# Order of the first loads in a conditioned mixture-of-experts kernel: x tiles, expert numbers, bias rows

### What does this kernel compute?

```python
Wg = W[id]; bg = b[id]                                # x (4,256,256), W (16,256,256), id (4,)
h = jnp.einsum('bsi,bio->bso', x, Wg) + bg[:, None, :]
xf = h.reshape(-1, 256)
y = swiglu(xf, sw1, sw2, sw3)                         # 352 shared hidden units
scores = softmax(xf @ gate_w); weights, indices = top_k(scores, 2)
cw = zeros((1024, 8)).at[arange(1024)[:, None], indices].add(weights)
for e in range(8):
    y = y + cw[:, e:e+1] * swiglu(xf, rw1[e], rw2[e], rw3[e])      # 176 hidden units each
out = x + y
```

### Which lines change?

SyncE issues x tiles 2 and 3 first; then it reads all four numbers in one load of several registers, and issues condition tiles 0 and 3. ScalarE issues condition tile 1 ahead of the bias rows, no longer behind them. GpSimd and ScalarE read their single number through the same new function.

```diff
-        def condition_in(queue, engine, b):
-
-            expert = engine.value_load(ids[0:1, b:b + 1], min_val=0, max_val=NE - 1)
+        def experts_by(engine_type, first, last):
+
+            _, experts = nc.values_load_multi_w_load_instructions(ids[0:1, first:last], engines=(engine_type,),
+                                                                  min_val=0, max_val=NE - 1)
+            return experts
+
+        def condition_in(queue, b, expert):
+
             queue.dma_start(cw_raw[:, b].unsqueeze(1),
                             cond_w_tiled[bass.ds(expert, 1)].rearrange("e p k o -> p e k o")).then_inc(cw_in[b], 16)
...
         @block.sync
         def _(sp):
-            condition_in(sp, nc.sync, 0)
             sp.dma_start(x_sb[:, 2], x_tiled[2]).then_inc(x_in[2], 16)
-            condition_in(sp, nc.sync, 3)
             sp.dma_start(x_sb[:, 3], x_tiled[3]).then_inc(x_in[3], 16)
+            expert_0, _, _, expert_3 = experts_by(mybir.EngineType.SP, 0, B)
+            condition_in(sp, 0, expert_0)
+            condition_in(sp, 3, expert_3)
...
-            condition_in(pool, nc.gpsimd, 2)
+            expert_2, = experts_by(mybir.EngineType.Pool, 2, 3)
+            condition_in(pool, 2, expert_2)
...
             act.dma_start(x_sb[:, 1], x_tiled[1]).then_inc(x_in[1], 16)
+            expert_1, = experts_by(mybir.EngineType.Activation, 1, 2)
+            condition_in(act, 1, expert_1)
             act.dma_start(bias_rows[:, :], cond_b).then_inc(bias_in, 16)
-            condition_in(act, nc.scalar, 1)
```

### What does the profiler show before the change?

One profiled execution on the slowest core, in us unless ns is written; L12 is line 12 of the kernel. 1 busy time (PEld: TensorE's weight loads), 2 busy tenths in 40 slices (PEclk: granted clock), 3 DMA queues, 4 the chain that ended last, 5 costly groups with the idle time before them and its releaser, 6 DMA issues.

```text
span 137.6 us, 2234 instructions
## 1 busy us (share of the span) xinstructions
PE 131.9 (96%) x757; PEld 114.7 (83%) x757; DVE 67.4 (49%) x123; ACT 55.9 (41%) x103; POOL 32.6 (24%) x40
## 2 busy tenths in 40 slices
PE   7999999999999999996999999999999999999990
PEld 5787877888988989895898898988989898898990
DVE  0037666895204647003783564625547254473662
ACT  3148835794242632410745342343432436321310
POOL 4226433130250220500235004050230503102000
PEclk9999999999999999999999999999999999999998
DMA  3799999600699999990000000000000000000034
GB/s 116 212 299 282 333 377 370 206 2 10 166 216 238 203 203 210 216 207 32 0 0 0 0 0 0 0 0 0 0 0 0 0 0 0 0 0 0 0 137 173
DMA packets 11286, 14.46 MB, mean 105 GB/s; under 512 B 1568, under 2 KB 8784, under 8 KB 11280
## 3 DMA queue, kind: packets, MB, share of 16 engines
q1 hardware_dynamic: 10576, 13.31, 36.2%
q10 hardware_dynamic: 592, 0.80, 1.8%
q0 software_dynamic: 112, 0.26, 0.8%
HBM read 13.30 MB, written 1.08 MB: 105 GB/s over the span
## 4 chain that ended last, share of the span: by engine, by line
PE 64%; DMA 18%; SPq 11%; issue 2%; DVE 2%; ACT 0%; DVEq 0%
PE bank L597 63%; DMA route_bc<-route_weights_by_expert 13%; SPq L244 7%; DMA x_sb<-in_x_dram 3%; SPq L200 3%; DMA route_weights_by_expert<-routeT 1%; SPq L201 1%; DVE gated L455 1%; DVE x_sb L554 1%; DVE g_lo L432 0%; PE bank L590 0%; DVE hidden L455 0%; PE bank L692 0%; SPq L209 0%; ACT routeT L401 0%
## 5 line engine op out<-in xcount | busy, mean ns | idle before, releaser
L269 POOL TENSOR_TENSOR w_lo<-w_raw,w_hi 128x512 fp32r<-128x512 f32 (+4 forms) x29 | 27.8, 977 | 83.9 <-ACT w_hi L345 72.5
L597 PE MATMUL bank<-hT_hi,w_hi 128*128 128x512 f32 (+2 forms) x112 | 44.0, 393 | 1.3 <-DVE gated L455 1.3
L597 PE MATMUL bank<-hT_hi,w_lo 128*128 128x512 f32 (+2 forms) x112 | 43.8, 391 | 0.0
L597 PE MATMUL bank<-hT_lo,w_hi 128*128 128x512 f32 (+2 forms) x112 | 43.6, 389 | 0.0
L455 DVE TENSOR_TENSOR gated<-silu_a,bank 128x512 f32<-128x512 f32 x22 | 15.1, 687 | 45.4 <-PE bank L597 29.0
L597 PE MATMUL bank<-w_hi,g_lo 128*128 128x256 f32 (+1 forms) x112 | 31.7, 283 | 0.0
L597 PE MATMUL bank<-w_lo,g_hi 128*128 128x256 f32 (+1 forms) x112 | 31.7, 283 | 0.0
L597 PE MATMUL bank<-w_hi,g_hi 128*128 128x256 f32 (+1 forms) x112 | 31.6, 282 | 0.0
L361 ACT CAST g_hi<-hidden 128x512 fp32r<-128x512 f32 (+1 forms) x28 | 17.3, 619 | 32.3 <-DVE hidden L464 26.0
L352 ACT ACTIVATE silu_a<-bank 128x512 f32<-128x512 f32 (+1 forms) x28 | 16.7, 597 | 26.5 <-PE bank L597 26.4
L597 PEld LDWEIGHTS bank<-hT_hi,w_hi 128*128 128x128 f32 (+2 forms) x112 | 20.9, 187 | 5.7 <-issue 1.5
(11 more groups left out here) (62 smaller groups left out, 60.8 us busy)
## 6 DMA issues: line engine op xcount, KB each, us to landing
w_raw<-in_L_ffn_rw_dram SPq DMA_DIRECT2D x8, 352.0 KB, 6.7
route_bc<-route_weights_by_expert SPq DMA_DIRECT2D x4, 512.0 KB, 10.9
w_raw<-in_L_ffn_rw_dram SPq DMA_DIRECT2D x1, 1408.0 KB, 8.8
out_dram<-x_sb SPq DMA_DIRECT2D x4, 256.0 KB, 2.0
route_bc<-route_weights_by_expert SPq DMA_DIRECT2D x2, 448.0 KB, 11.7
w_raw<-in_L_ffn_sw_dram SPq DMA_DIRECT2D x3, 256.0 KB, 4.6
route_bc<-route_weights_by_expert SPq DMA_DIRECT2D x2, 384.0 KB, 11.3
route_bc<-route_weights_by_expert SPq DMA_DIRECT2D x2, 320.0 KB, 11.8
```

Of the source, the lines that this page charges most:

```text
L269: return nc.gpsimd.tensor_tensor(out_lo, raw, hi.bitcast(F32), ALU.subtract)
L597: last = nc.tensor.matmul(dst, w, v, start=start and n == 0, stop=stop and n == len(operands) - 1)
```

### What were the times without the change?

| | |
|---|---|
| median of 3 runs | 142.59 us (138.13 to 143.67) |
| the profiled execution | 139.61 us |
| its span | 137.6 us |
| TensorE matmul busy | 131.9 us, 96% |
| weight load busy | 114.7 us, 83% |
| VectorE, ScalarE, GpSimd busy | 67.4, 55.9, 32.6 us |
| mean granted clock | 0.996 |
| moved over the span | 14.46 MB, 105 GB/s |

### What was predicted before the run?

The prediction took the kernel to be bound by TensorE, busy 96% of the span. Bias matmul 2.1 us late, less 0.27 us back at x tile 3, gave 1.8; from 142.59 it forecast 144.2 us, range 140.5 to 146.8.

### What happened to the run time?

Run time went up by 2.8%.

The changed kernel took 143.1 us, median of 10 runs (141.67 to 147.56); the kernel before, also in 10 runs, 141.41 us (138.07 to 144.72). Both kernels have slower executions among their runs, so the ratio is taken from the undisturbed ones alone: it is 1.0285, 95% interval 1.0211 to 1.0358, or about 4 us, where the medians are 1.7 us apart. The profiled spans are 140.7 us after and 137.6 us before.

A forecast was written before the change was run, and what follows sets the result against it.

The forecast's parts named there:

- Everything behind TensorE's start moves with it: TensorE's chain from x tile 3's turn on: a later start moves everything behind it, routing chain included, by the same amount.
- The bias rows are issued near 5.4 us, take 3.0 and land near 8.4, and the bias matmul starts 2.1 us late: ScalarE's bias rows, behind read and condition tile: landing near 8.4 us, TensorE standing from about 6.3, 2.1 us late.
- 2.1 less 0.27 is the whole loss: TensorE's start: 2.1 us late for bias rows, less at most 0.27 us back at x tile 3, loses 1.8 us.
- Condition tile 0 issued near 4.1 us, landed near 7.5, hidden: SyncE's read behind two x issues: tile issued near 4.1 us (3.11 before), landed near 7.5, hidden behind the bias wait.
- the prediction's cause: ScalarE's bias rows, issued after its read and condition tile, land late and make TensorE's bias matmul 2.1 us late.
- If the wider read takes one trip for each number: SyncE's read of four numbers: if so, condition tile 0 is later still and another microsecond is lost.
- The expert weights are issued 2.5 us earlier: Expert weight issues: some 2.5 us earlier, needing nothing, and perhaps slowing the bias rows by half a microsecond.
- The rival, a short read on ScalarE: ScalarE's new read takes about 1 us, bias lands near 6.4, kernel takes 142.4 us; no separate chance given.
- the sum: Whole kernel: 2.1 us late bias matmul less 0.27 us back gives 1.8 us, added to 142.59 us.

### Why was the prediction wrong in its sum and right in its direction?

**The main cause.** The change makes TensorE stand for late data in the first 9 us, and behind the waits it does its condition products at the lower of its two rates. The waits made the bias matmul 2.28 us later (8.58 instead of 6.30 us). The rate made sixteen matmuls of the condition products take 6.27 us (3.78 + 2.49) instead of 3.96 (1.99 + 1.97), 2.3 more. Together the split products began 4.65 us later, and the kernel took 1.0285 times as long (1.0211 to 1.0358). The two were separated by filler matmuls in TensorE's waits, with nothing else altered. In the changed kernel the first product then took 1.97 us and the split products began 2.07 us earlier. In the kernel before, moving the bias rows last cost 4.0% (1.7 to 6.2), and 1.3% (0.9 to 1.7) when the wait was filled.

**"Everything behind TensorE's start moves with it": right, with some given back.** The chain after the change is TensorE's from the bias matmul on. In the two profiles the split products moved by 4.65 us and the span by 3.1; of the difference 1.3 us is a wait of TensorE for the router's weights, at its first routed chunk, that the profile after does not have. Whether the change took it away is not shown, as the same wait was 2.9 us with the bias rows put back and 0.2 with more fillers.

**"The bias rows are issued near 5.4 us, take 3.0 and land near 8.4, and the bias matmul starts 2.1 us late": right in the end, partly by luck.** They were issued at 5.87 us, 0.5 later than said, took 2.57 us, 0.4 less, and landed at 8.44; the matmul was 2.28 us late.

**"2.1 less 0.27 is the whole loss": the step that failed.** It took the matmuls behind the wait at their old durations. TensorE had run from its fillers at 0.92 us with hardly a gap into the first condition product before. After, it stood 1.24 us for x tile 0, which the prediction did not foresee, and 0.91 us for the bias rows, and 2.3 us more went in the products.

That this rate is TensorE's clock is shown by one trace outright. With the bias rows alone moved last in the kernel before, the same eight matmuls took the same 3.78 us, and the granted clock in it reads 0.50, the lower of the two levels (1.2 GHz), from 8 to 14 us. In the changed kernel's trace it reads 1.00, the upper one (2.4 GHz), through the same slow product, so there the rate has to be read from the durations. (The granted clock over the span in 40 slices, that run first, the changed kernel second.)

```profile
PEclk9955999999999999999999999999999999999999
...
PEclk9999999999999999999999999999999999999999
```

A wait did not always cost the rate. In the changed kernel the rate had not yet risen when the waits came (turn of x 1 in 1.06 us). In the kernel before with the bias rows last it had risen (0.60 us) and was lost over a wait of 2.73 us. Where it had risen and the waits were 0.9 to 1.3 us, as with fillers or with only the new form of the read, the products behind them took 1.96 to 1.99 us.

The Trainium skill, page "TensorE: Matmul & The Clock Gate", Part 1, describes the array at 1.2 GHz when it has been idle and at 2.4 GHz after sustained work; the ratio of 3.78 to 1.99 us, and its going away with fillers, agree. The same page, "Seeing it yourself", warns that such clock events in a trace have been unreliable, and the 1.00 of the changed kernel agrees.

**"Condition tile 0 issued near 4.1 us, landed near 7.5, hidden": wrong by 2 us, and only just hidden.** It was issued at 6.17 us. SyncE's read of the address took 2.60 us instead of 0.87, because four x tiles are now being moved when it reads; the two x issues ahead of it took 0.9 us, and the register work of four numbers was 0.75 us longer than of one. With the bias rows put back ahead of the read, TensorE waited for this tile until 9.40 us, 0.09 us before the changed kernel began the same product, did it at the lower rate all the same (3.75 us), and the kernel was 2.4% slower than before (0.8 to 4.1). So the prediction's cause was sufficient but not the only one: undoing what it blamed brought back 0.8 of the 4.65 us at the start of the split products.

**"If the wider read takes one trip for each number": no.** Four registers were read in 498 ns, one in 482.

**"The expert weights are issued 2.5 us earlier": wrong.** 7.20 us instead of 7.53, as the slow read ate the lead. With the new form of the read alone, in the old order, they were issued at 5.98 us, and condition tiles 1 and 2 took 1.6 and 3.1 us longer to land than before.

**The rival, a short read on ScalarE:** it took from 1.84 to 5.27 us, longer than the 3.06 us of before, so nothing came of it.

**The time and the chances.** 144.2 us was said and 143.1 measured, and the medians of ten runs rose by 1.7 us (141.41 to 143.1), next to the 1.8 of the sum. That closeness is luck. By the ratio the loss is about 4 us, over twice the sum; and the sum started from 142.59 us, a median of three runs (138.13, 142.59 and 143.67) far above the lowest. Within 2% was given 0.67 and slower by over 2% 0.28, while the ratio's interval lies wholly above 2%.

What stays open: how much of the loss the order of the x tiles has by itself (SyncE's x tiles first, with the old single reads, was not tried), why the granted clock shows the lower rate in one trace and not in another, and what the last 0.1 to 0.4 us of the address read wait for.

### What carries over to other kernels?

When a transfer that TensorE waits for is moved back, charge the wait and ask whether the work behind it runs at the lower rate; here each was worth about 2.3 us. Read the rate from the durations of equal matmuls, as the granted clock can miss it. Put a register read that gates a transfer ahead of bulk loads: the same read took 0.87 us ahead of them and 2.60 us behind 1 MB, and 1.77 us behind half of that. Before blaming one late input, ask when the next one would have come: here undoing the late bias rows brought back 0.09 us at the next product, since the condition tile was as late.

### What did the runs show of the hardware that was not expected?

- A register read from DRAM depends on the traffic around it. The address read took 0.87 us at the very start, 1.37 to 1.69 us with two x tiles issued ahead (kernel before), 1.74 to 1.94 us with four transfers of half the bytes, and 2.56 to 2.78 us with all four tiles (1.05 MB). GpSimd's read, with no x tile on its own queue, grew like the others (1.69 to 2.78 us). The Trainium skill, page "DMA: Bandwidth & Descriptors", "Latency and other measured facts", gives an HBM access as short on average and about ten times that at high load; the direction agrees.
- A load of four registers cost as much as one of one (498 and 482 ns). The Trainium skill, page "Runtime: NRT & Kernel Launch", "Instruction fetch mechanics", says that it is about 200 ns for each register even in bulk; the measurement decides, and it is otherwise here.
- Four x tiles issued together delayed the first of them: TensorE could begin to turn x tile 0 at 5.09 us instead of 3.79. The wait of 1.24 us that this made came right behind the fillers, before TensorE had reached its higher rate.
- The granted clock of a trace can miss a stretch at the lower rate: for equal matmuls of 3.78 us it read 0.50 in one trace and 1.00 in another.
